# The down product of the experts in 512-column matmuls, with single banks for gate and up

**Trace summary.** How to read it: one execution, slowest core, us unless ns; L and a number is a source line. 1 busy time by engine, 2 the same in 40 slices (tenths; PEclk the granted TensorE clock), 3 DMA queues, 4 the chain that set the end, 5 groups by cost and what they waited for, 6 DMA issues and landing times. The chain is left out here.

```text
span 3453.8 us, 87088 instructions
## 1 busy us (share of the span) xinstructions
PE 3071.0 (89%) x35228; PEld 2553.2 (74%) x35228; DVE 2386.9 (69%) x5233; ACT 1389.5 (40%) x2928; POOL 1631.9 (47%) x1800
## 2 busy tenths in 40 slices
PE   8449999999867999999999999999884499999998
PEld 8338999999734777777777777777663389999998
DVE  6756666666458888888888888788746566666664
ACT  2053333333223555455454554554440533333333
POOL 2125555554166555565555555554212145555542
PEclk9999999999967999999999999999995599999999
DMA  6612333232100000000000000000001023333321
GB/s 204 182 37 69 70 68 70 67 68 46 22 16 9 19 18 21 18 19 19 18 21 18 19 19 18 17 12 15 14 14 46 28 74 62 68 67 71 68 53 19
DMA packets 122605, 154.01 MB, mean 45 GB/s; under 512 B 27873, under 2 KB 108385, under 8 KB 122081
## 3 DMA queue, kind: packets, MB, share of 16 engines
q1 hardware_dynamic: 82608, 97.03, 9.1%
q0 software_dynamic: 30720, 42.62, 7.8%
q10 hardware_dynamic: 8880, 8.79, 0.7%
HBM read 101.34 MB, written 55.45 MB: 45 GB/s over the span
## 5 line engine op out<-in xcount | busy, mean ns | idle before, releaser
L694 DVE TENSOR_TENSOR act_low<-th,act 128x512 fp32r<-128x512 f32 x320 | 368.1, 1150 | 223.3 <-ACT act L673 223.3
L673 ACT ACTIVATE act<-th 128x512 fp32r<-128x512 f32 x320 | 202.2, 632 | 596.4 <-DVE th L691 596.4
L688 DVE SCALAR_TENSOR_TENSOR th<-th,bank 128x512 f32<-128x512 f32 x320 | 219.1, 685 | 268.1 <-ACT th L670 267.9
L591 PE MATMUL bank<-wd,act 128*128 128x256 f32 x1280 | 363.9, 284 | 0.0
L591 PE MATMUL bank<-wd,act_low 128*128 128x256 f32 x1280 | 362.3, 283 | 0.0
L591 PE MATMUL bank<-wd_low,act 128*128 128x256 f32 x1280 | 362.2, 283 | 0.0
L670 ACT ACTIVATE th<-bank 128x512 f32<-128x512 f32 x320 | 191.3, 598 | 296.9 <-PE bank L591 287.3
L701 POOL DMA_INDIRECT d<-tmp_xn,source x160 | 168.3, 1052 | 298.4 <-ACT dT L650 163.3
L1013 PE MATMUL bank<-h2T,w_fc 128*128 128x128 f32 x2048 | 283.2, 287 | 3.4 <-ACT h2T L1139 0.6
L591 PE MATMUL bank<-dT,wg 128*128 128x512 f32 (+1 forms) x768 | 277.2, 361 | 3.0 <-DVE dT_low L680 3.0
L186 POOL TENSOR_SCALAR ro<-ro 128x8 f32<-128x8 f32 x64 | 13.6, 213 | 554.4 <-DVE ro L1279 554.4
(11 more groups left out here) (270 smaller groups left out, 7989.3 us busy)
## 6 DMA issues: line engine op xcount, KB each, us to landing
stage<-in_wg SPq DMA_DIRECT2D x16, 1024.0 KB, 4.8
stage<-in_wu SPq DMA_DIRECT2D x16, 1024.0 KB, 4.9
stage<-in_wd SPq DMA_DIRECT2D x16, 1024.0 KB, 5.2
x<-in_x SPq DMA_DIRECT2D x16, 512.0 KB, 6.0
tmp_xn<-xn ACTq DMA_DIRECT2D x16, 512.0 KB, 6.2
x<-tmp_x SPq DMA_DIRECT2D x64, 128.0 KB, 2.1
out<-x SPq DMA_DIRECT2D x64, 128.0 KB, 1.7
tmp_xn<-xn SPq DMA_DIRECT2D x64, 128.0 KB, 1.9
```

The costliest lines, as they stand in the source:

```text
L591: m = nc.tensor.matmul(out, left[x].bitcast(F32R), right[y].bitcast(F32R), start=first and n == 0, stop=last and n == 2)
L673: nc.scalar.activation(act_[t % RING][0][:, :].bitcast(F32R), th[q][:, :], ACT.Copy).then_inc(act_lead, 1)
L688: v.scalar_tensor_tensor(th[q][:, :], th[q][:, :], 1.0, self.bank[:, q, :], ALU.add, ALU.mult).then_inc(gate_used, 1)
L694: v.tensor_tensor(rest[:, :].bitcast(F32R), th[q][:, :], lead[:, :], ALU.subtract).then_inc(act_ready, 1)
```

**Timings so far.**

| | before |
|---|---|
| median of three runs | 3452.28 us |
| profiled execution, its own time | 3456.08 us |
| its span | 3453.8 us |
| busy PE / DVE / ACT / POOL | 3071.0 / 2386.9 / 1389.5 / 1631.9 us |
| mean granted TensorE clock | 0.958 |
| L591 matmuls `bank<-wd,act` (128x256) | 1280 |
| L670 ACT tanh of gate, 128x512 | 320 of 598 ns |
| L688 DVE gate multiply, 128x512 | 320 of 685 ns |
| L691 DVE up multiply, 128x512 | 320 of 688 ns |
| L673 ACT leading part, 128x512 | 320 of 632 ns |
| L694 DVE remainder, 128x512 | 320 of 1150 ns |
| PE idle before `bank<-dT,wg`, whole span | 3.0 us |

**Computes.**

```python
E, K, CF = 8, 2, 1.25
D, F = (256, 1024)
capacity = max(1, int(CF * N / E))          # N = 8192 tokens, so 1280 per expert
disp = disp[:, :capacity]                   # the tokens of each expert
g = jnp.einsum('ecd,edf->ecf', disp, wg)
u = jnp.einsum('ecd,edf->ecf', disp, wu)
eo = jnp.einsum('ecf,efd->ecd', jax.nn.silu(g) * u, wd)
```

**Patch.** The two parts of W_d are laid side by side in one tile, so that the leading part of the activation is multiplied with both in one matmul of 512 columns, and its remainder with the lead alone in one of 256. A tile's output now takes a whole bank, in two halves, which ScalarE (first half, scaled) and VectorE (second half, scaled and added) bring together. The four banks for this come from gate and up, which keep one each: a gate or up product now waits for the step just before it to have been read, not for the one before that. GpSimd's subtraction of 128x2048 becomes four of 128x512.

```diff
--- before.py
+++ after.py
@@ -524,13 +524,13 @@
             pair = lambda n, s: (sb(n, s), sb(n + "_low", s))
             wg = [pair(f"wg{u}", [P, KD, F]) for u in range(2)]
             wu = [pair(f"wu{u}", [P, KD, F]) for u in range(2)]
-            wd = [pair(f"wd{u}", [P, FB, D]) for u in range(2)]
+            wd = [sb(f"wd{u}", [P, FB, 2, D]) for u in range(2)]
             stage = sb("stage", [P, KD * F])
-            parts = (("wg", wg), ("wu", wu), ("wd", wd))
+            parts = (("wg", wg), ("wu", wu), ("wd", [(w[:, :, 0, :], w[:, :, 1, :]) for w in wd]))
             names = ("stage_here", "cut_lead", "weights_ready", "turned", "dT_lead", "dT_ready", "g_mm", "u_mm", "tanh", "gate_used", "h_ready",
-                     "act_lead", "act_ready", "down_mm", "eo_ready")
+                     "act_lead", "act_ready", "down_mm", "eo_half", "eo_ready")
             (stage_here, cut_lead, weights_ready, turned, dT_lead, dT_ready, g_mm, u_mm, tanh, gate_used, h_ready,
-             act_lead, act_ready, down_mm, eo_ready) = (self.sem("ex_" + n) for n in names)
+             act_lead, act_ready, down_mm, eo_half, eo_ready) = (self.sem("ex_" + n) for n in names)
             rows_here = [self.sem(f"ex_rows_here{q}") for q in range(2)]
             eo_kept = [self.sem(f"ex_eo_kept{q}") for q in range(2)]
             wt0, n0, t0 = turn * 3 * E, turn * CHUNKS, turn * STEPS
@@ -542,13 +542,18 @@
                 nc.sync.dma_start(stage[:, :].rearrange("p (k f) -> p k f", k=rows // P), self.rows(parts[k][0], e * rows, rows)).then_inc(stage_here, 16)
 
             def pool_cut(e, k):
-                lead, low = (t[:, :, :].rearrange("p a b -> p (a b)") for t in parts[k][1][e % 2])
+                lead, low = (t[:, :, :] for t in parts[k][1][e % 2])
+                whole = stage[:, :].rearrange("p (a b) -> p a b", b=lead.shape[2])
                 nc.gpsimd.wait_ge(stage_here, 16 * (wt0 + 3 * e + k + 1))
                 if e >= 2:
                     nc.gpsimd.wait_ge(down_mm if parts[k][0] == "wd" else u_mm, t0 + step0[(e - 1) * PER])
-                nc.gpsimd.tensor_copy(lead.bitcast(F32R), stage[:, :]).then_inc(cut_lead, 1)
+                nc.gpsimd.tensor_copy(lead.bitcast(F32R), whole).then_inc(cut_lead, 1)
                 nc.gpsimd.wait_ge(cut_lead, wt0 + 3 * e + k + 1)
-                nc.gpsimd.tensor_tensor(low.bitcast(F32R), stage[:, :], lead, ALU.subtract).then_inc(weights_ready, 1)
+                a, b = lead.shape[1:]
+                for i in range(4):
+                    some = (slice(None), slice(i // 2, i // 2 + 1), slice(i % 2 * b // 2, (i % 2 + 1) * b // 2)) if a < 4 else (slice(None), slice(i * a // 4, (i + 1) * a // 4))
+                    x = nc.gpsimd.tensor_tensor(low[some].bitcast(F32R), whole[some], lead[some], ALU.subtract)
+                x.then_inc(weights_ready, 1)
 
             sp_load(0, 0)
             if turn == 0:
@@ -601,10 +606,10 @@
                     t.then_inc(turned, 1)
 
                 def up(n, e, S, r, t):
-                    par, q, W, count = n % 2, t % 2, S * P, 4 // S
-                    for bank, wt, k_wt, free, signal in ((q, wg, 0, gate_used, g_mm), (2 + q, wu, 1, h_ready, u_mm)):
+                    par, W, count = n % 2, S * P, 4 // S
+                    for bank, wt, k_wt, free, signal in ((0, wg, 0, gate_used, g_mm), (1, wu, 1, h_ready, u_mm)):
                         nc.tensor.wait_ge(weights_ready, wt0 + 3 * e + k_wt + 1)
-                        need(nc.tensor, free, t0 + t - 1)
+                        need(nc.tensor, free, t0 + t)
                         for f in range(count):
                             for k in range(KD):
                                 fb = count * r + f
@@ -621,10 +626,12 @@
                     nc.tensor.wait_ge(act_ready, t0 + t + 1)
                     for f in range(count):
                         fb = count * r + f
+                        both = wd[e % 2][:, fb, :, :].rearrange("p h d -> p (h d)").bitcast(F32R)
                         for s in range(S):
                             at = f * W + s * P
-                            m = product(self.bank[:, 4 + s // 2, s % 2 * D:(s % 2 + 1) * D], [x[:, at:at + P] for x in act_[t % RING]], [w[:, fb, :] for w in wd[e % 2]],
-                                        fb == 0 and s % 2 == 0, fb == FB - 1 and s % 2 == 1)
+                            lead, low = (x[:, at:at + P].bitcast(F32R) for x in act_[t % RING])
+                            nc.tensor.matmul(self.bank[:, 2 + s, :], lead, both, start=fb == 0, stop=False)
+                            m = nc.tensor.matmul(self.bank[:, 2 + s, 0:D], low, both[:, 0:D], start=False, stop=fb == FB - 1)
                     m.then_inc(down_mm, 1)
 
                 prepare(0)
@@ -655,8 +662,7 @@
                     need(nc.scalar, eo_kept[par], upto(n) - 16 * chunks[n][1])
                     for s in range(chunks[n][1]):
                         at = tile0[n] + s
-                        o = nc.scalar.activation(eo_sb[par][:, s, :], self.bank[:, 4 + s // 2, s % 2 * D:(s % 2 + 1) * D], ACT.Copy, scale=self.share[:, at:at + 1])
-                    o.then_inc(eo_ready, 1)
+                        nc.scalar.activation(eo_sb[par][:, s, :], self.bank[:, 2 + s, 0:D], ACT.Copy, scale=self.share[:, at:at + 1]).then_inc(eo_half, 1)
 
                 leading(0)
                 for n, e, S, r, t in steps():
@@ -667,7 +673,7 @@
                     q, seen = t % 2, t0 + t + 1
                     nc.scalar.wait_ge(g_mm, seen)
                     need(nc.scalar, act_ready, seen - 2)
-                    nc.scalar.activation(th[q][:, :], self.bank[:, q, :], ACT.Tanh, scale=0.5).then_inc(tanh, 1)
+                    nc.scalar.activation(th[q][:, :], self.bank[:, 0, :], ACT.Tanh, scale=0.5).then_inc(tanh, 1)
                     nc.scalar.wait_ge(h_ready, seen)
                     need(nc.scalar, down_mm, seen - RING)
                     nc.scalar.activation(act_[t % RING][0][:, :].bitcast(F32R), th[q][:, :], ACT.Copy).then_inc(act_lead, 1)
@@ -679,19 +685,29 @@
                     v.wait_ge(dT_lead, n0 + n + 1)
                     v.tensor_tensor(dT[par][1][:, :, 0:W].bitcast(F32R), self.bank[:, 6:8, 0:W], dT[par][0][:, :, 0:W], ALU.subtract).then_inc(dT_ready, 1)
 
+                def out(n):
+                    for s in range(chunks[n][1]):
+                        at = tile0[n] + s
+                        v.wait_ge(eo_half, turn * tile0[CHUNKS] + at + 1)
+                        o = v.scalar_tensor_tensor(eo_sb[n % 2][:, s, :], self.bank[:, 2 + s, D:], self.share[:, at:at + 1], eo_sb[n % 2][:, s, :], ALU.mult, ALU.add)
+                    o.then_inc(eo_ready, 1)
+
                 low(0)
                 for n, e, S, r, t in steps():
+                    if n > 0 and r == 2:
+                        out(n - 1)
                     if middle(n, r - 1):
                         low(n + 1)
                     q, seen = t % 2, t0 + t + 1
                     v.wait_ge(tanh, seen)
-                    v.scalar_tensor_tensor(th[q][:, :], th[q][:, :], 1.0, self.bank[:, q, :], ALU.add, ALU.mult).then_inc(gate_used, 1)
+                    v.scalar_tensor_tensor(th[q][:, :], th[q][:, :], 1.0, self.bank[:, 0, :], ALU.add, ALU.mult).then_inc(gate_used, 1)
                     v.wait_ge(gate_used, seen)
                     v.wait_ge(u_mm, seen)
-                    v.tensor_tensor(th[q][:, :], th[q][:, :], self.bank[:, 2 + q, :], ALU.mult).then_inc(h_ready, 1)
+                    v.tensor_tensor(th[q][:, :], th[q][:, :], self.bank[:, 1, :], ALU.mult).then_inc(h_ready, 1)
                     v.wait_ge(act_lead, seen)
                     lead, rest = act_[t % RING]
                     v.tensor_tensor(rest[:, :].bitcast(F32R), th[q][:, :], lead[:, :], ALU.subtract).then_inc(act_ready, 1)
+                out(CHUNKS - 1)
 
             def pool():
                 def gather(n):
```

**Forecast.** The prediction took TensorE to bound the expert turns. From 3452 us it subtracted 15 for matmul starts, added 8 for waits at the gate bank and subtracted 2 for the quarters: 3443 us, between 3431 and 3470.

**After the run.** New time over old: 1.0042, so close to no change.

The change makes the kernel slower by 0.4%: 3468.69 us in the median of five runs (3463.94 to 3471.23) against 3455.97 us in five runs of the kernel before (3451.47 to 3457.02), a ratio of 1.0042 with an interval of 1.0028 to 1.0056. The profiled execution took 3463.94 us by its own time, 3462.1 us of span, 8.3 us more than the span before.

What follows compares the result with a forecast made beforehand.

Steps and rivals of the forecast that it cites:

- the way that the prediction held most likely (0.49): Whole kernel: faster by over 0.2%, chance 0.49, against 0.31 within 0.2% and 0.20 slower by over 0.2%.
- TensorE is the bound in the expert turns: Expert turns: TensorE busy for all of its 200 us, other engines have slack; only matmul stream and new TensorE waits count.
- The saving of one matmul's start in three, 15 us: Down product: three 256-column matmuls become one of 512 and one of 256, saving 0.011 us, times 1280, about 15 us.
- In a normal step tanh and multiply end 1.5 us after gate, and TensorE has 2.75 us: Normal step, single gate bank: the multiply ends 1.5 us after gate while up and down occupy TensorE for 2.75 us.
- The waits at step 3, 18 of 0.4 us, 8 us: Gate after step 2, without down product: copies delay the multiply; 0.4 us in 18 four-tile chunks following four-tile chunks, 8 us.
- The quarters let VectorE through: Weight split: with GpSimd's 4.51 us subtraction in quarters, VectorE's remainder gets through after one, so single banks cost nothing there.
- The strongest way to the other side: Weight splits: quarters never let VectorE in, gate bank about 1 us late in some 46 splits, about 3475 us; slower: 0.20.
- "A few us" won where the tokens are chosen: Where the tokens are chosen: the subtraction in quarters saves VectorE a few us, entered in the sum as 2 us.

**Why the prediction was wrong.**

**The main cause.** The kernel is slower because gate has only one PSUM bank. In step 2 of a chunk (counted from 0) TensorE has no down product to do between up and the next gate product. So it waits at the start of step 3 until VectorE has read the gate product of step 2, in every chunk of four tiles (32 of them) and also in the first and the last chunk of each turn: 36 waits, 17.2 us in the profiled run, where there were none before. The wide down product gives back 9.8 us. Two runs show it from either side. Single banks (with GpSimd's subtraction in quarters) in the old kernel with its old down product made it slower, 3472.2 us against 3455.4; and the changed kernel with nothing altered but the place of eight transposes, put where TensorE waited, took 3451.9 us against 3468.7.

The forecast was 3443 us from a base of 3452, that is, 9 us saved; measured was a loss of 12.7. The time lies within the range of 3431 to 3470 us all the same, near its upper end, but that is owed to the width of the range: the way that the prediction held most likely (0.49) was a faster kernel.

**TensorE is the bound in the expert turns: right.** Before the change it was busy for all of 200 us in a stretch of 200, and the losses and gains within the turns are those of its stream and its waits. With nothing but the subtraction cut in quarters, VectorE's remainders became 0.3 us shorter in the mean, and the time did not move (3455.4 us with and without).

**The saving of one matmul's start in three, 15 us: there was a saving, but of 9.8 us.** The prediction put a pair of matmuls (512 and 256 columns) at 0.347 us and the three of 256 that it replaces at 0.358, 0.011 us saved. Its own parts, 0.229 + 0.119, add up to 0.348. Worked out from the 1.39, 1.36 and 1.43 us of the step that it read, the saving is 0.009 us a pair, about 12 us in all and not 15. The 1280 pairs take 0.353 us each over the turns (225.8 us / 640), the triples 0.360 (230.7 / 640): 0.0077 us saved, 9.8 us in all. In the down product a matmul of 512 columns is followed by the next start after 0.2365 us on average, and one of 256 after 0.117; in up the 512 columns take 0.227. The prediction had taken the mean of gate and up. Why the down product differs, no run tells.

**"In a normal step tanh and multiply end 1.5 us after gate, and TensorE has 2.75 us": right, and there is no wait.** The chain ends 1.53 us after up's start, and up and down take 1.36 + 1.40 us.

**The waits at step 3, 18 of 0.4 us, 8 us: this is the step that failed.** The place was named rightly, but the prediction let only those chunks of four tiles wait that follow another chunk of four, 9 in a turn, and gave ScalarE's and VectorE's copies of the outputs as the reason. In fact the chain from gate over tanh to the multiply is longer than up even when no copies are in its way. Its own two numbers said so: the chain ends 1.5 us after gate, and up lasts 1.36. A stretch of the changed kernel's timeline shows the chain in a step without copies:

```profile
701.39 0.39 PE L596 MATMUL bank<-dT,wu 128*128 128x512 f32 x1
...
701.60 0.60 ACT L676 ACTIVATE th<-bank 128x512 f32<-128x512 f32 x1 [1.22 <-PE bank L596]
...
702.23 0.69 DVE L703 SCALAR_TENSOR_TENSOR th<-th,bank 128x512 f32<-128x512 f32 x1 [0.59 <-ACT th L676]
...
702.75 0.39 PE L633 MATMUL bank<-wd,act 128*128 128x512 f32 x1
```

Up starts at 701.39; the tanh starts 0.21 us later; the multiply ends at 702.92, 1.53 us after up's start. And here TensorE waits for the same chain, behind a chunk of two tiles, whose copies are done before the tanh:

```profile
270.96 0.39 PE L596 MATMUL bank<-dT,wu 128*128 128x512 f32 x1
...
271.16 0.60 ACT L676 ACTIVATE th<-bank 128x512 f32<-128x512 f32 x1 [0.55 <-PE bank L596]
...
271.79 0.69 DVE L703 SCALAR_TENSOR_TENSOR th<-th,bank 128x512 f32<-128x512 f32 x1 [0.48 <-ACT th L676]
...
272.62 0.47 PE L596 MATMUL bank<-dT,wg 128*128 128x512 f32 x1
```

The multiply ends at 272.48, and the next gate product starts 0.14 us after that, 1.66 us after up's start. Up would have given way after 1.36: 0.30 us of waiting where nothing follows up, neither a down product nor the transposes of the next chunk. That is what nearly all waits behind a chunk of two tiles measured, with the wide product and without it. Behind a chunk of four tiles it was 0.51 us and not 0.4. Of that, 0.30 are the bare chain; with ScalarE's copies, but without VectorE's new ones, it was 0.37, and VectorE's add 0.14. Six waits, five of them in the second turn, were about 0.7 us long; at each of them GpSimd's split of weights had held up VectorE's remainder just before (1.63 to 1.69 us in place of 0.69). Twice as many waits as counted make 17.2 us, and the slower first matmuls in gate and up 4.4 more: 21.6 us in place of 8.

**The quarters let VectorE through: right, and the change needs them.** With the subtraction whole the changed kernel took 3523.6 us, 55 us more. The Trainium skill says this in "SBUF — State Buffer", section "SBUF: two separate sides": VectorE and GpSimd take turns at a shared pair of ports, and the one that starts first keeps it for its whole instruction. The trace agrees: VectorE's remainder, with both inputs in SBUF, began 0.6 us after the split and lasted 4.51 us, until 0.55 us after the split was over, where alone it takes 0.69; and it took 1.22 us, once GpSimd's instruction was cut in four. The strongest way to the other side, four quarters that leave no gap for VectorE and 3475 us, did not happen: between 300 and 900 us the longest remainder was 5.1 us before and 2.1 after. The time came near its 3475 us by another way. That price was also too low: its own terms, 46 splits of 1 us beside the 15 saved and the 8 lost, add up to 3491 us, and with the subtraction whole the waits ahead of gate were 67.1 us in both turns and the time 3523.6.

**"A few us" won where the tokens are chosen: not seen.** With the quarters alone the medians were the same within 0.1 us.

Still open is why the part of the span outside the expert turns was 3.4 us shorter in the profiled run; it is smaller than the spread of the runs of one kernel, 7 us here. The granted clock may be the reason: between the turns, TensorE had the lower of its two levels (1.2 GHz) for 278.9 us before and for 272.5 us after. Of five profiled runs, the three with 269 to 273 us at that level took 1813 to 1816 us between the turns, the two with 279 to 283 us took 1817. No run sets this apart from the change.

**What to carry to other kernels.**

Before a double buffer is given up, look for the step in which the work between two uses of it is least, not at the normal one: here a down product of 1.4 us usually hid the chain, and the one step without it lost 0.3 to 0.7 us in each chunk of four tiles. Take the chain from the trace as a whole, from the start of what follows the producer to the producer's next start, with every hand-over in it: the tanh's 0.60 us and the multiply's 0.69 add up to 1.29, the chain took 1.66. And where such a hole stays, work that has to be done anyway can be moved into it: with the transposes moved there, the kernel took 3451.9 us and not 3468.7.

**What the runs showed of the hardware.**

- In a stream of fp32r matmuls at the full granted clock (2.4 GHz), 256 columns cost 0.117 to 0.120 us and 512 columns 0.227 to 0.2365 us from start to start. Two matmuls of 256 merged into one of 512 saved 0.008 us and no more. The weight loads last 0.19 us each in the trace, and yet matmuls with a load for each of them started 0.120 us apart.
- Four subtractions of 128x512 on GpSimd took 5.49 us beside VectorE where one of 128x2048 took 4.60, and VectorE's subtraction beside them took 1.22 us, 2.1 at most, where beside the whole it took 4.51.
- VectorE instructions held up for 4 us by GpSimd cost nothing with two gate banks (3455.4 us with and without) and 55 us with one (3523.6 and 3468.7).
